# Diagonal unit of block 1 moved ahead of its pair unit in a symmetric adjacency-attention kernel

## The chip, the cores and the metric

The kernel runs on one core of one Trainium2 chip. The time is device microseconds of one execution; a verdict on a change goes by the median of several. Four engines compute: TensorE (PE), VectorE (DVE), ScalarE (ACT) and GpSimd (POOL). SyncE (SP) issues the DMAs. Each works through its own instructions in the order in which they are written and meets the others only at semaphores.

## The reference

```python
y = jnp.linalg.norm(x, axis=-1, keepdims=True)       # x: 4096 x 128
A = x @ x.T / (y @ y.T) * b                          # cosines, 4096 x 4096
A = jnp.tanh(A / 8.0) * 8.0
A = jnp.exp(A) * A_shape                             # adjacency mask, not symmetric
A = A / jnp.sum(A, axis=-1, keepdims=True)
x1 = (A @ x) @ W.T + bias
out = layernorm(x + x1)                              # over the 128 features, eps 1e-5
```

## The kernel before, in words

The 4096 rows are cut into 8 blocks of 512. Before masking, exp(8 tanh(cos/8)) is symmetric, so only the 36 block pairs (a, k) with k <= a are computed. Each is a unit; a diagonal unit has k = a and one mask tile ("D"), a pair unit has k < a and two ("D" and "X"), since the same exponentials are masked once for the rows of each block. The list `places` sets the order of the units: (0,0), (1,0), (1,1), (2,0), (2,1), (2,2), (3,0) and so on, with (6,6) last.

The program of every engine is one loop over steps g. In step g PE computes the cosines of unit g into the PSUM tile S in two halves of six 512-column matmuls (`cosines`, L994; three float16 products stand for one float32 product). ACT turns each half into tanh (L538) and exp (L540). DVE multiplies with the mask tile M in place (`masked_X` L796, `masked_D` L805). Half h of the next unit's cosines may overwrite S only when both masks of that half are done. One step later PE multiplies the masked D tile with the projected values and adds up in the PSUM bank accD; the X tile has to be turned first (`turned`, L1016, into the two banks of the PSUM tile TZ), is split into float16 parts XH (ACT L547) and XL (DVE L811), and two steps later goes into the bank accX. When the last unit of a block row is through, DVE copies accD into `acc` (`add_D`, L828); until then PE may not begin the next block row in accD (`s_acc`). The pair and diagonal units of rows 0 and 1 take the D tile in float32 (`whole_D`, L1029). From row 2 on POOL splits it into DH (L435) and DL (L442), and PE uses these with the split values vH and vL (`high_D` L1043 and L1045, `low_D` L1051). In 12 later units (`QUEUED`) the X tile is split on ACT and POOL and turned by DMA.

Every block J needs preparation before its first use: the sums of squares and norms of its rows; the scaled rows turned by PE (`transpose_x`, L966) and split into xhi (ACT L496) and xlo (DVE L674); and the values x times W (`project`, L956), copied by ACT into v (L502) for blocks 0 to 2. Blocks 0 and 1 are prepared at the start. The table `PREP` gives the step for each of the others; there PE writes the turned rows into bank 0 of TZ and the projection into bank 1. The sums of squares of blocks 3 and 4 are on DVE (L692), those of 5 to 7 on POOL (L397, L402); DVE then computes the norms of blocks 3 to 7 in a chain of small operations (`rest_of_norms`, L725 to L741) and their largest (`largest_norm`). PE sums it (L1086), `common_scale` makes one factor f from it (L774 to L782), and the values are split with f: vH on ACT (`value_high`, L510) and vL on DVE (`value_low`, L681). All three blocks' worth is done in step 2.

The order of the first DMAs is written out by hand; a ring of 9 buffers M0 to M8 holds the mask tiles.

Of the kernel before, what the change touches and what calls it, by code (L numbers as in the profile page):

```python
# [5 lines left out]
def adj_attention_layernorm(nc, x, xt, adj, wt, bias, b, out):  # L6
# [7 lines left out]
    C = 4  # L14
# [11 lines left out]
    with ctx:  # L26
# [156 lines left out]
        places = [(a, k) for a in range(NB) for k in range(a + 1) if (a, k) != (NB - 2, NB - 2)]  # L183
        places.append((NB - 2, NB - 2))
        units = []
        tiles = 0
# [67 lines left out]

        PREP = {1: 2, 3: 3, 6: 4, 10: 5, 15: 6, 21: 7}
        SCALED = {1: 2, 2: 3, 5: 4, 9: 5, 14: 6, 20: 7}
# [28 lines left out]
        def _(sp):  # L285
# [45 lines left out]
            load_x(5)  # L331
            load_xt(1)
            load_x(3)
            load_x(6)
            load_x(4)
            load_x(7)
            load_X(units[1])
            load_D(units[1])
            load_xt(2)
            load_D(units[2])  # L340
            load_xt(3)
            sp.dma_start(biasb[:, :], bias.rearrange("(o n) -> o n", o=1).to_broadcast([P, D])).then_inc(s_bias, 16)
            for g in range(UNITS):
                if g + 3 in PREP and PREP[g + 3] > 3:
                    load_xt(PREP[g + 3])
                load_X(unit(g + 3))
                load_D(unit(g + 3))
                turn_by_queue(units[g])
# [21 lines left out]
        def _(pool):  # L370
# [57 lines left out]
            def parts_D(t):  # L428
                if t.d >= 2:
                    pool.wait_ge(s_aggD, t.g - 1)  # L430
                for h in range(2):
# [12 lines left out]
                    if t.queued and h == 1:  # L444
                        low_queued(t, 1)

            for J in range(LATER, NB):
                sums_of_squares(J)
                if J == LATER:
                    scaled(FIRST)  # L450
            for g in range(UNITS):
# [26 lines left out]
        def _(act):  # L478
# [5 lines left out]
            def sums_of_squares(J):  # L484
                act.wait_ge(s_x[J], 16)
                for m in range(C * J, C * J + (C if J == 1 else 2)):
                    done = nc.scalar.activation(junk[:, m % C, :], xrow[:, m, :], ACT.Square,
                                                accum_out=ssq[:, m:m + 1])
                done.then_inc(s_ssqA, 1)
# [100 lines left out]
            for g in range(UNITS):  # L590
                t, p1 = units[g], unit(g - 1)
                for h in range(2):
# [10 lines left out]
                    if t.queued and h == 1:  # L603
                        high_queued(t, 1)
                        high_D(t)
                    if g in PREP and g > 1 and h == 0:
                        J = PREP[g]
                        operand(J, TZ[:, 0, :])
                        value_high(J, by_chunk(TZ[:, 1, :]))
                        if J == LASTBLOCK:  # L610
                            value_whole(J, TZ[:, 1, :].rearrange("p (c n) -> p c n", n=D))
                if g == 0:
                    value(0, TZ[:, 0, :])
                if g == 1:
                    value(1, TZ[:, 1, :])
                    operand(2, TZ[:, 0, :])
                    value(2, TZ[:, 1, :])
                if g == 2:
                    for J in range(3):
                        value_high(J, v[J][:, :, 0:F])  # L620
# [34 lines left out]
        def _(dve):  # L655
# [64 lines left out]
            def rest_of_norms():  # L720
                rest = slice(C * ROOTS, NC)
                i32 = mybir.dt.int32
                dve.wait_ge(s_ssqV, C * (LATER - ROOTS))
                dve.wait_ge(s_sqP, 4 * (NB - LATER))
# [150 lines left out]
            for g in range(STEPS):  # L875
# [12 lines left out]
                for h in range(2):  # L888
# [17 lines left out]
                    if g == 0 and h == 0:  # L906
                        sums_of_squares(3)
                if g == 0:
                    largest_weight()
                    sums_of_squares(4)  # L910
                if g == 1:
# [3 lines left out]
                    largest_norm()  # L915
                if g == 2:
                    for J in range(3):
                        value_low(J, v[J][:, :, 0:F])
                    restored()
# [28 lines left out]
        def _(pe):  # L948
# [36 lines left out]
            def cosines(t):  # L985
                p1 = unit(t.g - 1)
                pe.wait_ge(s_lo, t.a + 1)
                for c in range(C):
                    if c % 2 == 0 and p1 is not None:
                        pe.wait_ge(s_mD, 2 * p1.g + c // 2 + 1)  # L990
                        if p1.pair:
                            pe.wait_ge(s_mX, 2 * p1.q + c // 2 + 1)
# [6 lines left out]
            def turned(t, k):  # L999
# [3 lines left out]
                if n >= 2:  # L1003
                    pe.wait_ge(s_LX, n - 1)
                if k < 2 and t.g in PREP:
                    pe.wait_ge(s_lo, PREP[t.g] + 1)
                    if t.g == 1:
                        pe.wait_ge(s_v, 3)
                    else:
                        pe.wait_ge(s_vL, PREP[t.g] + 1)  # L1010
                    if PREP[t.g] == LASTBLOCK:
                        pe.wait_ge(s_vN, 1)
# [69 lines left out]

            def sum_of_norms():
                pe.wait_ge(s_gmax, 2)
                pe.wait_ge(s_lo, 2)
                nc.tensor.matmul(accX[:, 0:1], ones[:, :], gmax[:, :], start=True, stop=True) \  # L1086
                    .then_inc(s_gsum, 1)
# [39 lines left out]
            for g in range(UNITS):  # L1127
# [5 lines left out]
                if g == 0:  # L1133
                    pe.wait_ge(s_wc, 3)
                    project(0, TZ[:, 0, :])
                    project(1, TZ[:, 1, :])
                    sums_of_weights()
                if g == 1:
                    whole_D(p1)
                if g in PREP:  # L1140
                    J = PREP[g]
# [68 lines left out]
```

## Time and profile before

| | us |
|---|---|
| median of 3 runs | 329.14 (329.08 to 329.64) |
| the profiled execution | 330.48 |
| its span in the trace | 328.8 |
| PE busy | 315.9 (96%) |
| DVE busy | 248.9 (76%) |
| ACT busy | 256.2 (78%) |
| POOL busy | 277.6 (84%) |

The span goes from the first to the last recorded instruction. A matmul's recorded duration (0.38 us for 512 float16 columns) reaches over the start of the next one, which comes 0.215 us after its own start. So sums here are made from start to start, and an idle time that a row shows in brackets is counted from the modelled end. All 40 slices of the span have the clock row PEclk at 9 tenths or more.

### The profile page before, as it was taken

How to read it: one execution, taken by the hardware profiler on the slowest of the kernel's cores; microseconds unless marked ns; L12 is line 12 of the kernel's file. 1: busy time of each engine (PE TensorE's matmuls, PEld its weight loads, DVE VectorE, ACT ScalarE, POOL GpSimd, SP SyncE). 2: the span in 40 equal slices, each digit the busy share in tenths (PEclk: the TensorE clock that was granted, in tenths of full speed). 3: DMA queues.
4: the chain of work that ended last, by engine and by line, in shares of the span. 5: the costliest groups of instructions: out<-in, count | busy, mean ns of one | idle time of the engine just before them, and what ended most of it. 6: DMA issues, size and time to landing. Idle time of an engine off the chain costs nothing.

```text
span 328.8 us, 4800 instructions
## 1 busy us (share of the span) xinstructions
PE 315.9 (96%) x1626; PEld 169.4 (52%) x1626; DVE 248.9 (76%) x391; ACT 256.2 (78%) x428; POOL 277.6 (84%) x200
## 2 busy tenths in 40 slices
PE   6979999999999999999999999989999999999994
PEld 5535545555555445545555455444545455464564
DVE  4799986679647876479769378696677778888786
ACT  6757969667876978687869669787968769787695
POOL 2371189989999999999999999999999978979845
PEclk9999999999999999999999999999999999999999
DMA  6999973799379559999569998699999999655007
GB/s 182 394 415 416 402 285 66 187 419 383 67 196 422 150 107 400 238 400 360 171 127 410 211 376 320 157 324 305 288 331 286 365 287 358 152 196 106 3 3 254
DMA packets 63480, 86.43 MB, mean 263 GB/s; under 512 B 51552, under 2 KB 52320, under 8 KB 55264
## 3 DMA queue, kind: packets, MB, share of 16 engines
q1 hardware_dynamic: 63312, 86.06, 80.0%
q8 instruction: 13, 0.21, 0.2%
q14 instruction: 11, 0.09, 0.1%
q10 hardware_dynamic: 144, 0.07, 0.1%
HBM read 71.43 MB, written 2.10 MB: 224 GB/s over the span
## 4 chain that ended last, share of the span: by engine, by line
PE 50%; POOL 23%; DVE 9%; ACT 6%; issue 5%; DMA 4%; SPq 2%; POOLq 0%; DVEq 0%; ACTq 0%
PE S L994 14%; POOL DL L442 12%; PE accX L1070 5%; PE accX L1069 5%; PE accD L1051 5%; POOL DH L435 5%; PE accD L1043 5%; PE TZ L1016 5%; PE accD L1045 5%; PE accX L1080 4%; DMA M<-in_adj 4%; DVE M L805 4%; POOL XSL L425 4%; ACT S L538 2%; ACT S L540 2%
## 5 line engine op out<-in xcount | busy, mean ns | idle before, releaser
L442 POOL TENSOR_TENSOR DL<-M,DH 128x1024 f16<-128x1024 f32 x64 | 135.9, 2133 | 3.2
L538 ACT ACTIVATE S<-S,scale 128x1024 f32<-128x1024 f32 x72 | 78.5, 1090 | 51.1 <-PE S L994 48.9
L796 DVE SCALAR_TENSOR_TENSOR M<-S,M 128x1024 f32<-128x1024 f32 x56 | 68.3, 1219 | 47.2 <-ACT S L540 47.0
L805 DVE SCALAR_TENSOR_TENSOR M<-S,M 128x1024 f32<-128x1024 f32 x72 | 87.6, 1216 | 12.2 <-ACT S L540 12.1
L540 ACT ACTIVATE S<-S 128x1024 f32<-128x1024 f32 x72 | 72.6, 1008 | 2.3
L435 POOL CAST DH<-M 128x1024 f16<-128x1024 f32 x52 | 54.0, 1038 | 13.2 <-DVE M L805 13.0
L994 PE MATMUL S<-xhi 128*128 128x512 f16 x140 | 53.2, 380 | 3.0 <-DVE M L805 2.9
L425 POOL TENSOR_TENSOR XSL<-M,XSH 128x1024 f16<-128x1024 f32 x24 | 51.3, 2139 | 3.4 <-ACT XSH L555 3.3
L994 PE MATMUL S<-xlo,xhi 128*128 128x512 f16 x140 | 53.1, 379 | 0.0
L994 PE MATMUL S<-xhi,xlo 128*128 128x512 f16 x140 | 53.1, 379 | 0.0
L1043 PE MATMUL accD<-DH,vH 128*128 128x512 f16 x128 | 48.6, 379 | 1.9 <-POOL DH L435 1.9
L1045 PE MATMUL accD<-DH,vL 128*128 128x512 f16 x128 | 48.5, 379 | 0.0
L1069 PE MATMUL accX<-XH,vH 128*128 128x512 f16 x112 | 42.4, 379 | 0.0
L1070 PE MATMUL accX<-XH,vL 128*128 128x512 f16 x112 | 42.4, 379 | 0.0
L811 DVE TENSOR_TENSOR XL<-TZ,XH 128x512 f16<-128x512 f32 x64 | 41.0, 682 | 1.9 <-ACT XH L547 1.8
L547 ACT ACTIVATE XH<-TZ 128x512 f16<-128x512 f32 x64 | 34.8, 596 | 9.6 <-PE TZ L1016 9.5
L1016 PE MATMUL TZ<-ident,M 128*128 128x128 f32 x256 | 33.6, 274 | 0.0
L1016 PEld LDWEIGHTS TZ<-ident,M 128*128 128x128 f32 x256 | 29.7, 141 | 6.7 <-issue 0.6
L1051 PE MATMUL accD<-DL,vH 128*128 128x512 f16 x128 | 32.8, 379 | 0.0
L1080 PE MATMUL accX<-XL,vH 128*128 128x512 f16 x112 | 28.7, 379 | 0.0
L555 ACT ACTIVATE XSH<-M 128x1024 f16<-128x1024 f32 x24 | 25.3, 1054 | 0.0
L994 PEld LDWEIGHTS S<-xhi 128*128 128x128 f16 x140 | 13.7, 98 | 22.4 <-DVE M L805 8.8
(137 smaller groups left out, 357.9 us busy)
## 6 DMA issues: line engine op xcount, KB each, us to landing
M<-in_adj SPq DMA_DIRECT2D x64, 1024.0 KB, 8.6
xrow<-in_x SPq DMA_DIRECT2D x8, 256.0 KB, 9.2
xT<-in_xt SPq DMA_DIRECT2D x8, 256.0 KB, 9.3
out<-xrow SPq DMA_DIRECT2D x7, 256.0 KB, 2.1
XH<-XSH SPq DMA_TRANSPOSE x12, 5.2
XL<-XSL SPq DMA_TRANSPOSE x12, 4.3
out<-xrow SPq DMA_DIRECT2D x3, 64.0 KB, 1.9
wrow<-in_wt SPq DMA_DIRECT2D x1, 64.0 KB, 3.7
```

The costliest lines, as they stand in the source:

```text
L425: nc.gpsimd.tensor_tensor(XSL[:, part, :], M[slot(t.tileX)][:, part, :], XSH[:, part, :], ALU.subtract).then_inc(s_XSL, 1)
L435: nc.gpsimd.tensor_copy(DH[t.d % 2][:, part, :], M[slot(t.tileD)][:, part, :]).then_inc(s_HDP, 1)
L442: nc.gpsimd.tensor_tensor(DL[t.d % 2][:, part, :], M[slot(t.tileD)][:, part, :], DH[t.d % 2][:, part, :], ALU.subtract).then_inc(s_LD, 1)
L538: nc.scalar.activation(half, half, ACT.Tanh, scale=scale[:, :]).then_inc(s_tanh, 1)
L540: nc.scalar.activation(half, half, ACT.Exp, scale=8.0).then_inc(s_E, 1)
L796: nc.vector.scalar_tensor_tensor(tile, S[:, part, :], PSCALE, tile, ALU.mult, ALU.mult) \
L805: nc.vector.scalar_tensor_tensor(tile, S[:, part, :], PSCALE, tile, ALU.mult, ALU.mult) \
L994: done = nc.tensor.matmul(S[:, c, :], left[:, C * t.k + c, :], flat(right[:, block_of(t.a), :]), start=n == 0, stop=n == 2)
L1016: done = nc.tensor.transpose(TZ[:, k % 2, P * c:P * c + P], M[slot(t.tileX)][:, c, P * k:P * k + P], ident[:, :])
L1043: nc.tensor.matmul(accD[:, :], vH[:, m, :], DH[t.d % 2][:, c, :], start=t.opens and c == 0, stop=False)
L1045: nc.tensor.matmul(accD[:, :], vL[:, m, :], DH[t.d % 2][:, c, :], start=False, stop=False)
L1069: nc.tensor.matmul(accX[:, :], vH[:, m, :], right, start=i == 0, stop=False)
```

## The change

The two units of block row 1 change places: (1,1) becomes unit 1, and (1,0) becomes unit 2. What goes with it:

- PE: the projection of block 1 moves from step 0 to step 1, behind the float32 product of unit 0. The turning of block 2 moves from step 1's end into the middle of the cosines of unit 1. The projection of block 2 moves to step 2 and goes into accX in place of TZ. Block 3 is prepared in step 5 in place of step 3.
- DVE: in step 0 both masks and `largest_weight` come ahead of the sums of squares of block 3. The sums of block 4 go from DVE to ACT, behind the exponentials of unit 1. The splitting of the values (vL) and `restored` go from step 2 to step 3.
- ACT: the copies of the values of blocks 1 and 2 follow their projections; vH goes to step 3.
- POOL: the scaling of block 2 stands ahead of all its sums.
- SP: the masks of unit 1 are loaded behind x blocks 5, 3 and 6; then come x blocks 7 and 4, the transposed block 1, the masks of unit 2 and the transposed block 2.
- The pair unit (1,0) is no longer followed by a diagonal unit, so its sum is no longer a `late` one.

```diff
         places.append((NB - 2, NB - 2))
+        places[1], places[2] = places[2], places[1]
...
-        PREP = {1: 2, 3: 3, 6: 4, 10: 5, 15: 6, 21: 7}
+        PREP = {1: 2, 5: 3, 6: 4, 10: 5, 15: 6, 21: 7}
...
             load_D(units[0])
             load_x(5)
-            load_xt(1)
             load_x(3)
             load_x(6)
+            load_D(units[1])
+            load_x(7)
             load_x(4)
-            load_x(7)
-            load_X(units[1])
-            load_D(units[1])
+            load_xt(1)
+            load_X(units[2])
+            load_D(units[2])
             load_xt(2)
-            load_D(units[2])
-            load_xt(3)
...
+            scaled(FIRST)
             for J in range(LATER, NB):
                 sums_of_squares(J)
-                if J == LATER:
-                    scaled(FIRST)
...
+                    if g == 2 and h == 0:
+                        value(2, accX[:, :])
...
                 if g == 1:
+                    sums_of_squares(4)
                     value(1, TZ[:, 1, :])
                     operand(2, TZ[:, 0, :])
-                    value(2, TZ[:, 1, :])
-                if g == 2:
+                if g == 3:
                     for J in range(3):
                         value_high(J, v[J][:, :, 0:F])
...
                     if g == 0 and h == 0:
-                        sums_of_squares(3)
+                        largest_weight()
                 if g == 0:
-                    largest_weight()
-                    sums_of_squares(4)
+                    sums_of_squares(3)
...
-                if g == 2:
+                if g == 3:
                     for J in range(3):
                         value_low(J, v[J][:, :, 0:F])
                     restored()
...
                 for c in range(C):
+                    if t.g == 1 and c == 2:
+                        pe.wait_ge(s_v, 1)
+                        transpose_x(2, TZ[:, 0, :])
...
             def sum_of_norms():
+                pe.wait_ge(s_v, 3)
...
                     project(0, TZ[:, 0, :])
-                    project(1, TZ[:, 1, :])
                     sums_of_weights()
                 if g == 1:
                     whole_D(p1)
-                if g in PREP:
+                if g == 1:
+                    project(1, TZ[:, 1, :])
+                if g == 2:
+                    project(2, accX[:, :])
+                if g in PREP and g > 1:
```

The order on PE from the projection of block 0 (TZ<-wcT,xT0) to the float32 product of unit 0 (accD<-M0,v0) and what follows it, the first row of each piece of work, before and then now; xT1 belongs to the projection of block 1, xs0 to the turning of block 2:

```order
L956 MATMUL TZ<-wcT,xT0 128x128 [waits s_xt0,s_wc]
L956 MATMUL TZ<-wcT,xT1 128x128 [waits s_xt1]
L1093 MATMUL accD<-wabs,ones 128x128 [waits s_lo,s_ones,s_wc]
L994 MATMUL S<-xhi 128x512 [waits s_mD,s_lo]
L994 MATMUL S<-xhi 128x512 [waits s_mD]
L1029 MATMUL accD<-M0,v0 128x512 [waits s_mD,s_wmax,s_v]
L966 MATMUL TZ<-ident,xs0 128x128 [waits s_xsP,s_v,s_lo]
```

```order
L957 MATMUL TZ<-wcT,xT0 128x128 [waits s_xt0,s_wc]
L1098 MATMUL accD<-wabs,ones 128x128 [waits s_lo,s_ones,s_wc]
L998 MATMUL S<-xhi 128x512 [waits s_mD,s_lo]
L967 MATMUL TZ<-ident,xs0 128x128 [waits s_xsP,s_v]
L998 MATMUL S<-xhi 128x512 [waits s_mD]
L1033 MATMUL accD<-M0,v0 128x512 [waits s_mD,s_wmax,s_v]
L957 MATMUL TZ<-wcT,xT1 128x128 [waits s_xt1]
```

The projection of block 1 went behind the float32 product, and the turning of block 2 stands between the two halves of the cosines.

The order on DVE from the second mask of unit 0 (M0) on, each kind of row once, before (s_x4 marks the squares of block 4; M2 and M1 are the X and D masks of unit 1) and then now (xlo is block 2's, M1 the only mask of unit 1, M3 and M2 those of unit 2):

```order
L805 SCALAR_TENSOR_TENSOR M0<-S,M0 128x1024 [waits s_E]
L753 TENSOR_REDUCE wmax<-accD 128x1 [waits s_wsum]
L692 ISA squares,ssq<-xrow 128x128 [waits s_ssqV,s_x4]
L796 SCALAR_TENSOR_TENSOR M2<-S,M2 128x1024 [waits s_M2,s_E]
L805 SCALAR_TENSOR_TENSOR M1<-S,M1 128x1024 [waits s_M1,s_E]
L674 TENSOR_TENSOR xlo<-TZ,xhi 128x512 [waits s_hi]
L828 COPY acc<-accD 128x512 [waits s_aggD]
L725 TENSOR_REDUCE ssq<-acc 128x12 [waits s_sqP,s_ssqV]
L749 TENSOR_REDUCE gmax<-norm 128x1 [waits s_gmax]
L805 SCALAR_TENSOR_TENSOR M3<-S,M3 128x1024 [waits s_M3,s_E]
```

```order
L807 SCALAR_TENSOR_TENSOR M0<-S,M0 128x1024 [waits s_E]
L693 ISA squares,ssq<-xrow 128x128 [waits s_x3]
L807 SCALAR_TENSOR_TENSOR M1<-S,M1 128x1024 [waits s_M1,s_E]
L675 TENSOR_TENSOR xlo<-TZ,xhi 128x512 [waits s_hi]
L830 COPY acc<-accD 128x512 [waits s_aggD]
L727 TENSOR_REDUCE ssq<-acc 128x12 [waits s_sqP,s_ssqA,s_ssqV]
L751 TENSOR_REDUCE gmax<-norm 128x1 [waits s_gmax]
L798 SCALAR_TENSOR_TENSOR M3<-S,M3 128x1024 [waits s_M3,s_E]
L807 SCALAR_TENSOR_TENSOR M2<-S,M2 128x1024 [waits s_M2,s_E]
```

The chain of the norms stood behind four masks of a pair unit and ahead of two of a diagonal one; now it stands behind two and ahead of four.

The order on DVE from the second masks of unit 3 (M5 and M4) now; before, the three vL operations stood ahead of the first masks of unit 3:

```order
L798 SCALAR_TENSOR_TENSOR M5<-S,M5 128x1024 [waits s_E]
L807 SCALAR_TENSOR_TENSOR M4<-S,M4 128x1024 [waits s_E]
L813 TENSOR_TENSOR XL0<-TZ,XH0 128x512 [waits s_HX] x2
L682 SCALAR_TENSOR_TENSOR vL<-v0,f,vH 128x4x127 [waits s_vH]
L682 SCALAR_TENSOR_TENSOR vL<-v1,f,vH 128x4x127 [waits s_vH]
L682 SCALAR_TENSOR_TENSOR vL<-v2,f,vH 128x4x127 [waits s_vH]
L789 TENSOR_SCALAR restore<-restore,grow 128x129 [waits s_id,s_rows]
L830 COPY acc<-accD 128x512 [waits s_aggD]
```

The last row is `add_D` of block row 1, which now has the vL operations straight ahead of it.

## Rows read from the trace of the kernel before

**Rows 1.** Windows: stretch, length, busy (count) of PE, PEld, DVE, ACT, POOL; clock; DMA
```profile
20.00:50.00 30.00, 29.75 (x141) 16.34 (x140) 27.55 (x51) 22.97 (x29) 11.21 (x12) 1.00 0.91 366
82.00:320.00 238.00, 236.01 (x1222) 122.65 (x1221) 178.64 (x247) 191.50 (x318) 223.08 (x139) 1.00 0.79 246
```

**Rows 2.** Timeline of PE: start, duration, idle before it in brackets
```profile
9.85 0.63 PE L978 MATMUL S<-xlo,xhi 128*128 128x512 f16 x1
13.11 1.05 PE L956 MATMUL TZ<-wcT,xT 128*128 128x128 f32 x8
14.70 1.16 PE L956 MATMUL TZ<-wcT,xT 128*128 128x128 f32 x8 [0.53 <-DMA xT<-in_xt]
15.69 0.39 PE L1093 MATMUL accD<-wabs,ones 128*128 128x128 f32 x2
...
19.28 0.39 PE L994 MATMUL S<-xhi 128*128 128x512 f16 x1 [1.90 <-DVE M L805]
...
35.88 0.60 PE L966 MATMUL TZ<-ident,xs 128*128 128x128 f32 x4
36.32 1.06 PE L956 MATMUL TZ<-wcT,xT 128*128 128x128 f32 x8
37.21 3.60 PE L1029 MATMUL accD<-M,v 128*128 128x512 f32 x8
40.65 0.38 PE L1069 MATMUL accX<-XH,vH 128*128 128x512 f16 x1
...
44.09 0.39 PE L994 MATMUL S<-xhi 128*128 128x512 f16 x1 [0.25 <-DVE M L805]
...
47.13 0.38 PE L1043 MATMUL accD<-DH,vH 128*128 128x512 f16 x1
```

**Rows 3.** The chain that ended last: start, duration, piece of work
```profile
9.17 13.18 DMA M<-in_adj
127.60 2.59 PE S L994 x12
```

**Rows 4.** Timeline of DVE
```profile
14.02 1.23 DVE L805 SCALAR_TENSOR_TENSOR M<-S,M 128x1024 f32<-128x1024 f32 x1 [0.16 <-ACT S L540]
15.36 0.29 DVE L692 CUSTOM_DVE_ANT_0 squares<-xrow 128x128 f32<-128x128 f32 x1
...
15.91 1.11 DVE L692 CUSTOM_DVE_ANT_0 squares<-xrow 128x128 f32<-128x128 f32 x1
...
18.00 1.21 DVE L805 SCALAR_TENSOR_TENSOR M<-S,M 128x1024 f32<-128x1024 f32 x1
...
26.44 0.68 DVE L828 COPY acc<-accD 128x512 f32<-128x512 f32 x1
...
30.09 1.22 DVE L805 SCALAR_TENSOR_TENSOR M<-S,M 128x1024 f32<-128x1024 f32 x1
...
35.51 2.06 DVE L681 SCALAR_TENSOR_TENSOR vL<-v,f,vH 128x508 f16<-128x508 f32 x3
37.48 0.28 DVE L787 TENSOR_SCALAR restore<-restore,grow 128x129 f32<-128x129 f32 x1
```

**Rows 5.** Timeline of ACT
```profile
15.02 1.01 ACT L540 ACTIVATE S<-S 128x1024 f32<-128x1024 f32 x1
15.94 0.59 ACT L502 ACTIVATE v<-TZ 128x508 f32<-128x508 f32 x1
17.41 1.09 ACT L538 ACTIVATE S<-S,scale 128x1024 f32<-128x1024 f32 x1 [0.88 <-PE S L994]
```

**Rows 6.** Timeline of POOL
```profile
15.80 1.08 POOL L411 TENSOR_TENSOR xs<-xrow,rn 128x512 f32<-128x512 f32 x1
...
44.09 1.04 POOL L435 CAST DH<-M 128x1024 f16<-128x1024 f32 x1 [0.26 <-DVE M L805]
45.21 2.13 POOL L442 TENSOR_TENSOR DL<-M,DH 128x1024 f16<-128x1024 f32 x1
```

**Rows 7.** Timeline of PE in step 6
```profile
63.82 0.39 PE L1043 MATMUL accD<-DH,vH 128*128 128x512 f16 x1 [0.48 <-POOL DH L435]
```

More of the change, by code:

```diff
@@ L331, in _ @@
             load_x(5)
-            load_xt(1)
             load_x(3)
             load_x(6)
+            load_D(units[1])
+            load_x(7)
             load_x(4)
-            load_x(7)
-            load_X(units[1])
-            load_D(units[1])
+            load_xt(1)
+            load_X(units[2])
+            load_D(units[2])
             load_xt(2)
-            load_D(units[2])
-            load_xt(3)
             sp.dma_start(biasb[:, :], bias.rearrange("(o n) -> o n", o=1).to_broadcast([P, D])).then_inc(s_bias, 16)
             for g in range(UNITS):
-                if g + 3 in PREP and PREP[g + 3] > 3:
+                if g + 3 in PREP and PREP[g + 3] > 2:
                     load_xt(PREP[g + 3])
@@ L485, in sums_of_squares @@
                 act.wait_ge(s_x[J], 16)
-                for m in range(C * J, C * J + (C if J == 1 else 2)):
+                for m in range(C * J, C * J + (2 if J in (0, 2) else C)):
                     done = nc.scalar.activation(junk[:, m % C, :], xrow[:, m, :], ACT.Square,
@@ L722, in rest_of_norms @@
                 i32 = mybir.dt.int32
-                dve.wait_ge(s_ssqV, C * (LATER - ROOTS))
+                dve.wait_ge(s_ssqV, C)
+                dve.wait_ge(s_ssqA, 4)
                 dve.wait_ge(s_sqP, 4 * (NB - LATER))
@@ L1004, in turned @@
                     pe.wait_ge(s_LX, n - 1)
+                if k < 2 and t.n == 0:
+                    pe.wait_ge(s_lo, 3)
+                    pe.wait_ge(s_v, 2)
                 if k < 2 and t.g in PREP:
                     pe.wait_ge(s_lo, PREP[t.g] + 1)
[L1007 to L1010, printed above, removed]
+                    pe.wait_ge(s_vL, PREP[t.g] + 1)
                     if PREP[t.g] == LASTBLOCK:
```

## The prediction, as it was put on record before the changed kernel ran

> **What bounds the kernel now.** I read the windows first. PE is busy 236.0 of the 238 us from 82 to 320, and POOL 223.1 [rows 1]. So what PE is late at 80 us stays in the time; at most about 2 us of small waits could swallow it. Then the timeline of PE for the waits near the start, since the change touches steps 0 to 5 only. A bracket is idle time from the modelled end; matmuls start 0.215 us apart (twelve in 2.59 [rows 3]), so 0.17 is added to count from start to start. There are four such waits up to step 5: for the transposed block 1 (0.53+0.17 = 0.70), for the second mask of unit 0 (1.90+0.17 = 2.07), for a mask in step 4 (0.25+0.17 = 0.42), and some 0.1 around the projection at 14.70, which ends 0.99 after its start where others take 0.89 [rows 2]. Sum 3.3 us. In step 6 PE waits once more, for POOL, 0.48+0.17 = 0.65 [rows 7]. Last, DVE, ACT and POOL, for the durations of the chain that I lay out below: I let the new order run, with the durations of the rows.
>
> **Durations.** PE, start to start: half a cosine 1.30, a turning 0.44 (35.88 to 36.32), a projection 0.89 (36.32 to 37.21), a float32 product 3.44 (37.21 to 40.65) [rows 2]. A mask 1.22, the next one 1.13 after its start; 0.07 from its end to PE. ACT makes half a unit's exponentials in 2.04, and 2.13 pass until the data are there (the second exp ends at 15.02+1.01 = 16.03, the copy of v starts at 15.94 [rows 5]).
>
> **Step 0 and 1.** What goes: the wait for the transposed block 1 (0.70), and most of the 2.07, since the squares stood ahead of the second mask of unit 0 and made it start at 18.00 although its exponentials were there at 16.03 [rows 4, 5]. What comes: PE is through with the projection and the weight sums at 13.11+0.89+0.23 = 14.23 and finds the first mask not done; that ends at 14.02+1.23 = 15.25, so the cosines start at 15.32, a new wait of 1.09. First half to 16.62, turning of block 2 to 17.05, second mask 16.06+1.23+0.07 = 17.36 (wait 0.31), second half to 18.65, float32 product to 22.09, projection of block 1 to 22.98, last result 0.16 later at 23.14.
>
> The masks of unit 1 don't come late. The last of the first loads (5.56 MB behind each other) landed at 9.17+13.18 = 22.35 [rows 3]; the transposed block 1 (2.56 MB) just ahead of 14.70 [rows 2]. That is 0.39 MB per us, so mask tile M1, now 3.81 MB deep, lands at 17.9, the transposed block 1 (4.56 MB) at 19.8, and block 2's (6.81 MB) at 25.6, when PE asks for it (25.57). It may be 0.9 late at no cost, since PE waits behind it anyway.
>
> The four squares of block 3 lie now at 17.2 beside POOL's sums. One took 1.11 while POOL's operation of 15.80 to 16.88 ran, 0.29 without [rows 4, 6]: it ended 0.14 after POOL's. From that alone the four take 0.9 to 4.4 us. Even then both masks of unit 1 are done at 24.1, and PE, ACT and DVE need them from 22.98 and 24.27. Cost 0. The squares of block 4 on ACT begin at 20.9; they are four operations of a quarter of the width of the v copy (0.59 [rows 5]), so of 0.15 to 0.59 each: at 0.3 they end at 22.1, ahead of 23.14, and at most 0.1 late. The scaling on POOL at 9.6 delays nobody.
>
> **Step 2, the chain of the norms.** ACT copies v of block 1 and xhi of block 2 after 23.14, xhi is there at 24.24. DVE, idle since 22.2, makes xlo (24.27), add_D (24.87) and the norms. From add_D to the next mask took 30.09-26.44 = 3.65 [rows 4], so the masks of unit 2 start at 28.52. They are four, where before it were two: D of the first half ends at 28.52+1.13+1.22 = 30.87, of the second at 33.13. PE has finished cosines (25.57), projection (26.46), product of unit 1 (29.90) and the sum of norms at 30.04. Waits: 30.04 to 30.94, 0.90; then 32.23 to 33.20, 0.97. f is ready at 33.6.
>
> **Step 3 and 4, the values.** PE: second half to 34.49, turnings to 35.38, product of unit 2 to 38.82, turnings to 39.71, first half of unit 4 to 41.00, second half (its mask ends at 40.58) to 42.30, turnings to 43.19. Now it asks for accD, so for add_D of unit 2. DVE: masks of unit 3 at 34.60 and 35.73, XL, masks at 38.23 and 39.36, XL to 41.69, then vL x3 (35.51 to 37.48, 1.97) and restored (0.2), add_D 43.86 to 44.54. ACT's vH come just ahead (41.1 to 42.3). So far a wait of 43.19 to 44.60, 1.4 us.
>
> But vL reads v and vH, both in SBUF, and POOL now works beside it: the second D mask of unit 3 ends at 40.58, POOL's DH starts at 40.64 and DL 1.12 later, at 41.76, for 2.13 [rows 6]. Before, vL ran at 35.5, when POOL had nothing to do (its DH of 44.09 is the second of unit 3; from 20 to 50 it is busy 11.2 of 30 us [rows 1, 6]). The trace shows no vL beside a DL. Bounds: nothing (the mask at 18.00 took 1.21 beside POOL, but it reads one input from PSUM [rows 4]) and the whole of a DL, 2.1 us, as the square shows it, which also has both inputs in SBUF. I take 2.1, since the square is the nearest row: the first vL gets in at 41.69, DL is next, the second vL starts at 44.4. add_D ends at 46.6, PE's wait is 3.5.
>
> The Trainium skill (SBUF — State Buffer, "Who interferes with whom") says so in general: a DVE instruction with two SBUF inputs and a GpSimd instruction that reads SBUF exclude each other, and the one that starts first keeps the ports to its end. The square's 1.11 agrees; by this rule the second vL loses the whole DL.
>
> **The sum.** Waits up to PE's high_D of unit 3: 1.09+0.31+0.90+0.97+3.5 = 6.8, before 3.3: 3.5 us lost. The work is the same, only block 3's preparation (1.33) comes in step 5, where DVE and ACT have a diagonal unit's load; after it PE is 3.5 behind in all. In step 6 PE asks for POOL's DH of unit 5 3.5 later, and POOL (by my chain at the same 63.8 as before) is ready: the 0.65 goes. Net 3.5-0.65 = +2.8 us. From step 7 on all engines stand to each other as before, only later. The profiled span becomes 328.8+2.8 = 331.6, its execution (1.7 above the span) 333.3. The median of the runs lay 1.34 below the profiled execution; the same difference gives 329.14+2.8 = 331.9.
>
> **Rivals.** (1) Nothing holds vL up: the wait in step 4 is 1.4, the sum 1.4-0.65 = +0.7, 329.8. For it: no row shows vL itself held; against: the square.
> (2) The new order is not slower, but faster: DVE's lead decides. If DVE left the norms 0.9 us earlier than my 28.52 (the point is 27.6, when PE asks for the mask at 30.04), both waits in step 3 (1.87) would go, vL would end ahead of POOL's DL, and of the last wait nothing would be left: 1.4 against 3.3 before and 0.65 on top, -2.5, 326.6. Against it: DVE's chain hangs on the projection of block 1, behind 3.44 us of product, and 3.65 of norms are dependent operations that nothing shortens.
> (3) Later waits absorb some: the 2 us of idle time from 82 to 320 [rows 1]. With case 1's 0.7 that gives no change, 329.1 to 329.6. Against: a wait in a loop PE, ACT, DVE, PE moves with PE.
> (4) The wait of 3.5 us drops PE's clock. The granted clock is 1.00 in every window [rows 1], with waits up to 1.90; but a matmul of 512 columns took 0.63 at 9.85 and 0.38 later [rows 2], so the lower level (1.2 GHz) shows in durations. At worst the 9.85 us up to that row repeat at the lower level and half of them is lost, 4.9; at least nothing. Taking the middle, 2.4 us more: 334.3.
>
> **Chances.** My forecast 0.50 (331.9, own range 331.2 to 332.7); case 1 0.20; case 2 0.10; case 3 0.12; case 4 0.08. A measurement of this kernel tells 0.2% (0.66 us) from no change; case 1 lies on that edge, 0.12 of it slower and 0.08 the same. So slower 0.70, same 0.20, faster 0.10. The range goes from 328.6 (case 3) to 333.4 and leaves out cases 2 and 4.
>
> **What would show it.** Right: PE waits of about 1.1 ahead of the cosines of unit 1, 0.9 and 1.0 in step 3 for masks, and 3.5 ahead of high_D of unit 3, released by add_D; a group vL x3 of about 4 us in place of 2.06 beside a DL; no wait for POOL's DH in step 6; step 7 starting at 70.1 in place of 67.3. Wrong: if vL x3 takes 2.0 (case 1); if DVE reaches the masks of unit 2 by 27.6 (case 2); if matmuls behind 46.7 take 0.63 (case 4); if step 7 starts late, but the end does not (case 3).

## The result, and the profile after

| | before | after |
|---|---|---|
| median, us | 329.11 (4 runs, 328.68 to 329.64) | 333.24 (4 runs, 333.18 to 335.18) |
| ratio, 95% interval | | 1.0139 (1.0114 to 1.0163) |
| span of the profiled execution | 328.8 | 331.5 |
| PE busy | 315.9 | 315.9 |
| DVE, ACT, POOL busy | 248.9, 256.2, 277.6 | 248.8, 257.5, 278.4 |

The change makes the kernel slower. The forecast was 331.9, with a range to 333.4: the median lies 1.3 us above the forecast, and the ratio, applied to 329.14, gives 333.7, just outside the range. The interval leaves no doubt that it is slower. The busy times are almost those of before, so the loss is waiting, or the same instructions at another clock. The busy times and the clock row on the page of after:

```profile
PE 315.9 (95%) x1626; PEld 169.3 (51%) x1626; DVE 248.8 (75%) x383; ACT 257.5 (78%) x436; POOL 278.4 (84%) x200
...
PEclk9999979999999999999999999999999999999999
```

Before, the clock row had 9 in every slice. Now the sixth slice has 7. The windows around it, of after (length; busy time and count of PE, PEld, DVE, ACT, POOL; granted clock; DMA share; GB/s), and the long stretch behind:

```profile
45.00:46.00 1.00, 1.00 (x3) 0.38 (x4) 1.00 (x2) 0.79 (x1) 0.00 (x0) 0.50 0.71 295
46.00:47.00 1.00, 1.00 (x3) 0.30 (x2) 1.00 (x2) 0.96 (x1) 0.00 (x0) 0.50 0.28 115
47.00:48.00 1.00, 1.00 (x4) 0.39 (x3) 1.00 (x3) 0.10 (x1) 0.80 (x1) 0.50 0.08 33
...
82.00:320.00 238.00, 235.96 (x1217) 121.96 (x1216) 179.39 (x247) 191.48 (x308) 224.51 (x139) 1.00 0.81 250
```

A granted clock of 0.50 is the lower level, 1.2 GHz. From 82 to 320 PE is busy 235.96 of 238 us, where it was 236.01 [rows 1]: nothing was given back there. What goes before it is in the timeline of PE, of after (start, duration; in brackets the idle time before and who ended it):

```profile
8.25 1.04 PE L976 MATMUL S<-xhi 128*128 128x512 f16 x4 [0.69 <-ACT xhi L495]
...
13.80 0.38 PE L998 MATMUL S<-xhi 128*128 128x512 f16 x1 [1.24 <-DVE M L807]
...
24.69 1.16 PE L957 MATMUL accX<-wcT,xT 128*128 128x128 f32 x8 [0.58 <-DMA xT<-in_xt]
...
29.38 0.38 PE L998 MATMUL S<-xhi 128*128 128x512 f16 x1
...
31.60 0.39 PE L998 MATMUL S<-xhi 128*128 128x512 f16 x1 [0.76 <-DVE M L807]
...
44.97 0.59 PE L1047 MATMUL accD<-DH,vH 128*128 128x512 f16 x1 [3.26 <-DVE vL L682]
45.35 0.63 PE L1049 MATMUL accD<-DH,vL 128*128 128x512 f16 x1
...
47.91 0.55 PE L1049 MATMUL accD<-DH,vL 128*128 128x512 f16 x1
48.30 0.38 PE L1073 MATMUL accX<-XH,vH 128*128 128x512 f16 x1
...
69.96 0.38 PE L998 MATMUL S<-xhi 128*128 128x512 f16 x1
```

Two things are to be seen. The long wait forecast ahead of `high_D` of unit 3 is there, 3.26 us. And behind it the matmuls of 512 columns take 0.63 and start 0.43 apart until 48.30; before, `high_D` of this unit began with 0.38 [rows 2], and 0.215 lies between the starts at that level. Eight matmuls lose 3.33 - 8 x 0.215 = 1.6 us. The row names vL as what ended the wait; `add_D` (44.19 + 0.68 = 44.87) came after it and is what PE waited for last. The cause of the wait is on DVE, beside POOL. DVE of after, then POOL of after:

```profile
26.93 1.22 DVE L798 SCALAR_TENSOR_TENSOR M<-S,M 128x1024 f32<-128x1024 f32 x1
...
38.95 1.28 DVE L813 TENSOR_TENSOR XL<-TZ,XH 128x512 f16<-128x512 f32 x2
40.15 3.93 DVE L682 SCALAR_TENSOR_TENSOR vL<-v,f,vH 128x508 f16<-128x508 f32 x3
...
44.19 0.68 DVE L830 COPY acc<-accD 128x512 f32<-128x512 f32 x1
```

```profile
39.10 1.04 POOL L435 CAST DH<-M 128x1024 f16<-128x1024 f32 x1 [0.38 <-DVE M L807]
40.22 2.65 POOL L442 TENSOR_TENSOR DL<-M,DH 128x1024 f16<-128x1024 f32 x1
```

The three vL took 2.06 before [rows 4] and 3.93 now, and POOL's DL lies in the middle of them, itself 0.5 longer than its 2.13 [rows 6]. One line of the view of that source line, of after (ns, shortest, median and longest), shows that a single one of the three paid, and the timeline of DVE from 40.95 to 41.10 that it was the second:

```profile
L682 DVE SCALAR_TENSOR_TENSOR vL<-v,f,vH x3: 740/741/2616, 40.1 to 43.3; 128x508 f16<-128x508 f32 x3
...
40.80 2.62 DVE L682 SCALAR_TENSOR_TENSOR vL<-v,f,vH 128x508 f16<-128x508 f32 x1
```

The first vL had begun at 40.15; DL, issued at 40.22, went in behind it, and the second vL took 2.62 us, 1.88 more than 0.74. `add_D`, which PE waits for, stands behind all three. A drop to 0.50 for some 3.3 us makes a mean clock of 0.995 over the run; three of the four runs of after have that, the fourth (335.18) has 0.986.

### The profile page after: what moved, and what is told of

It reads as the page before. It is cut to its first block, busy times and chain, and to the rows that moved or that the text cites. A ratio compares the mean times of both kernels' runs of the same rounds, so it can differ in the third digit from the quotient of the medians.

```text
span 331.5 us, 4797 instructions
## 1 busy us (share of the span) xinstructions
PE 315.9 (95%) x1626; PEld 169.3 (51%) x1626; DVE 248.8 (75%) x383; ACT 257.5 (78%) x436; POOL 278.4 (84%) x200
## 4 chain that ended last, share of the span: by engine, by line
PE 60%; POOL 20%; DVE 8%; ACT 7%; issue 5%; POOLq 0%; ACTq 0%; DVEq 0%
PE S L998 17%; POOL DL L442 10%; PE accD L1047 6%; PE accD L1055 5%; PE accD L1049 5%; PE TZ L1020 5%; PE accX L1074 5%; PE accX L1084 5%; PE accX L1073 5%; POOL DH L435 4%; POOL XSL L425 3%; DVE M L807 3%; ACT S L537 3%; ACT S L539 2%; DVE M L798 1%
## 5 line engine op out<-in xcount | busy, mean ns | idle before, releaser
L1047 PE MATMUL accD<-DH,vH 128*128 128x512 f16 x128 | 49.5, 387 | 4.8 <-DVE vL L682 3.3
L1049 PE MATMUL accD<-DH,vL 128*128 128x512 f16 x128 | 49.4, 386 | 0.0
```

Source lines behind the costliest of these rows:

```text
L1047: nc.tensor.matmul(accD[:, :], vH[:, m, :], DH[t.d % 2][:, c, :], start=t.opens and c == 0, stop=False)
L1049: nc.tensor.matmul(accD[:, :], vL[:, m, :], DH[t.d % 2][:, c, :], start=False, stop=False)
```

## The experiments

All were run with the kernel before beside them on the same chip, whose medians were 329.16, 329.05 and 329.05 in the three groups. "Ratio" is against that.

Two theories stood at the start. One: the loss is one overlap, DL of unit 3 beside vL, with the drop of the clock that follows from it; the rest of the new order costs nothing. Its rival: the rest, the waits for masks in steps 1 and 3, costs too. Beside them stood the question of what the profile of before is worth, since its execution (330.48) lies outside the times of the other runs.

**The kernel before again** (b_again: no edit).

> The kernel before, unchanged, profiled a second time. The profiled execution of the changed kernel came through its first step 1.4 us earlier than that of before (block 0's projection at 11.73 against 13.11), because its matmuls went over to 0.38 us at 8.25 instead of 12.25. Theory 1: when TensorE's clock rises at the start is chance and has nothing to do with the change. Then this profile can show an early rise too, with a span of about 327.4 and a projection near 11.7, and its time stays 329.1. Rival: the change brings the early rise. Then the projection of block 0 is at 13.1 again and the span 328.8.

Measured: 329.35 (10 runs, 328.09 to 330.55), ratio 0.9994 (0.9971 to 1.0017). The profiled execution has a span of 327.7, 1.1 less than the first profile of the same program. PE of this run:

```profile
7.92 1.04 PE L975 MATMUL S<-xhi 128*128 128x512 f16 x4 [0.69 <-ACT xhi L496]
...
13.53 1.16 PE L956 MATMUL TZ<-wcT,xT 128*128 128x128 f32 x8 [1.47 <-DMA xT<-in_xt]
...
17.67 0.39 PE L994 MATMUL S<-xhi 128*128 128x512 f16 x1 [1.47 <-DVE M L805]
...
66.24 0.38 PE L994 MATMUL S<-xhi 128*128 128x512 f16 x1
```

The cosines of unit 0 start with four matmuls in 1.04. In the profile on which the prediction rests they ran at 0.63 each and 0.43 apart, at 9.85 and until 12.25. So the profiled execution of before is one in which the higher clock (2.4 GHz) came late, and it cost less than the 1.9 us that the matmuls lost, since the wait for the transposed block 1 was 0.53 [rows 2] in place of 1.47. The granted clock in the windows says 1.00 for both there; only the durations tell, and they are those that stand beside 0.50 in after. The Trainium skill (TensorE: Matmul & The Clock Gate, "Part 1: The HAM clock gate") says that the number of slow matmuls at a kernel's start differs from run to run of the same kernel; this pair of traces agrees, with eight matmuls of 512 columns more in one than in the other.

What follows: the profile of after (8.25, 1.04) has the early start, and belongs beside this one, 327.7. The spans then differ by 331.5 - 327.7 = 3.8 us, 0.3 of it because the cosines of unit 0 began 0.33 later in the one run, a start that lies between 7.73 and 8.29 in the profiles here with the early start.

**DL of unit 3 waits for vL** (a_dl_waits).

```diff
+                    if t.g == 3 and h == 1:
+                        pool.wait_ge(s_vL, 3)
                     nc.gpsimd.tensor_tensor(DL[t.d % 2][:, part, :], M[...][:, part, :],
```

> The changed kernel, with one wait more: POOL's second DL of unit 3 starts only when the three vL operations are done. Theory 1 (POOL's operation and a vL with both inputs in SBUF exclude each other, and the long wait of PE behind it lowers the clock): vL x3 takes 2.0 us in place of 3.93, PE's wait ahead of high_D of unit 3 falls from 3.4 to about 1.5, its eight matmuls take 0.38 in place of 0.63, the granted clock stays 1.00: 1.9 + 1.6 us less than the changed kernel, 329.7. Rival 2 (vL is late by ACT's vH): vL x3 stays at 3.9, time 333.2. Rival 3 (the clock falls by chance or by the earlier waits): 1.9 less only, 331.3, with the clock at 0.50 somewhere between 40 and 50.

Measured: 329.48 (10 runs, 329.34 to 330.31), ratio 1.0009 (0.9999 to 1.0020), span 327.7. PE, DVE and POOL of this run:

```profile
42.88 0.38 PE L1049 MATMUL accD<-DH,vH 128*128 128x512 f16 x1 [1.39 <-DVE vL L684]
...
39.93 2.06 DVE L684 SCALAR_TENSOR_TENSOR vL<-v,f,vH 128x508 f16<-128x508 f32 x3
...
42.13 2.13 POOL L444 TENSOR_TENSOR DL<-M,DH 128x1024 f16<-128x1024 f32 x1 [2.21 <-DVE vL L684]
```

vL is back at 2.06, the wait of PE fell from 3.26 to 1.39, its matmuls take 0.38 again, and the span is 3.8 us shorter than that of after, at a price on POOL that nobody waits for. One overlap of 1.9 us made the difference: 1.9 us of waiting and, through the clock, 1.6 us more (the remaining 0.3 is the start: this run's first cosines began at 7.81, not 8.25). The mean clock of all ten runs is 0.998 or more. The first theory holds, to what these runs can tell; what is left of the new order differs from the kernel before by 0.09% with an interval that just includes nothing.

**PE kept at work during the wait** (a_filler: 15 matmuls that nobody reads, ahead of `high_D` of unit 3).

```diff
+                if g == 4:
+                    pe.wait_ge(s_g, 1)
+                    for n in range(15):
+                        nc.tensor.matmul(accX[:, :], xhi[:, 0, :], flat(xhi[:, block_of(0), :]), start=True, stop=True)
```

> The changed kernel, with 15 more matmuls of 512 float16 columns into accX, whose results nobody reads, between the turnings of unit 3 and its high_D: 3.2 us of work laid into PE's wait of 3.4. Theory 1: vL x3 stays 3.93 and high_D starts at about 45 as before, but PE doesn't stand still, so the clock stays 1.00 and the eight matmuls take 0.38: 1.6 us less than the changed kernel, 331.6. Rival 3 (the clock falls by chance): it falls here too, 333.2. If fillers cost time by themselves, it is over 333.2.

Measured: 332.0 (5 runs, 331.41 to 333.31), ratio 1.0084 (1.0054 to 1.0113). PE of this run and DVE beside it:

```profile
43.15 3.40 PE L1172 MATMUL accX<-xhi 128*128 128x512 f16 x15
46.58 0.38 PE L1047 MATMUL accD<-DH,vH 128*128 128x512 f16 x1
...
41.75 3.93 DVE L682 SCALAR_TENSOR_TENSOR vL<-v,f,vH 128x508 f16<-128x508 f32 x3
```

vL is as slow as in after, and PE gets to `high_D` no sooner, but it had not stood still, and `high_D` runs at 0.38. This profiled run is again one with the late start (span 331.4, everything 1.6 later); three of the five runs had spans of 329.7 to 330.3 at a clock of 1.00. The three like runs of after had 331.4 to 331.5, so this is 1.1 to 1.8 us less; the medians of all runs, 332.0 and 333.24, are 1.2 apart. No run of the five has a mean clock under 0.997, and what is missing in the profiled one lies in its last 2.4 us, behind PE's last matmul. So the 1.6 us read from the timeline come from PE standing still, not from the overlap as such.

**add_D ahead of vL** (a_add_first).

```diff
-                if p2 is not None and p2.closes and 0 < p2.g < UNITS - 1:
+                if p2 is not None and p2.closes and 2 < p2.g < UNITS - 1:
...
                 if g == 3:
+                    add_D(units[2])
                     for J in range(3):
```

> The changed kernel, with add_D of unit 2 ahead of the three vL operations on DVE, at the end of step 3 instead of the start of step 4. PE's high_D of unit 3 then waits for the first vL only. Theory 1: add_D is done at 40.8; the first vL stands at 40.75, beside the DL that began at 40.22, and is held until 42.35, so high_D starts at about 42.6 in place of 44.97; a wait of 1.1 us doesn't lower the clock: 2.4 + 1.6 less, 329.2. Rival 2 (no exclusion): the first vL ends at 41.4, high_D starts at 41.55, 328.2.

Measured: 330.61 (10 runs, 330.29 to 332.32), ratio 1.0047 (1.0030 to 1.0064), span 329.0. PE:

```profile
42.99 0.39 PE L1048 MATMUL accD<-DH,vH 128*128 128x512 f16 x1 [1.24 <-DVE vL L682]
...
47.36 1.26 PE L1021 MATMUL TZ<-ident,M 128*128 128x128 f32 x8 [0.74 <-DVE XL L813]
```

A miss by 1.4 us: the clock stays up, but vL is still held (3.47 us), and DVE, late by it, delays the next XL. The time on DVE is not saved by letting PE go first; half of it comes back 4 us later as a wait for XL.

**Closing the remaining waits.** Three kernels on top of a_dl_waits. a_hi_dl puts `operand(2)` on ACT ahead of the squares of block 4; a_front also puts the copy of v of block 2 behind both exponentials; a_front_add also takes `add_D` ahead of vL, as above.

```diff
# a_hi_dl
                 if g == 1:
+                    operand(2, TZ[:, 0, :])
                     sums_of_squares(4)
                     value(1, TZ[:, 1, :])
-                    operand(2, TZ[:, 0, :])
# a_front: that and
-                    if g == 2 and h == 0:
+                    if g == 2 and h == 1:
                         value(2, accX[:, :])
```

> As the kernel in which POOL's DL waits for vL (329.5), and on ACT, in step 1, xhi of block 2 comes ahead of the squares of block 4 and of the copy of block 1's values. Theory 1 (DVE's chain of norms and masks is late because xhi stands behind the projection of block 1): DVE's xlo of block 2 starts at about 21.2 in place of 22.7, the masks of unit 2 start 1.45 us earlier, those of its second half then wait for their exponentials (28.5), and PE's wait for the last of them falls from 0.93 to about 0.3: 0.65 us less, 328.8. Rival (DVE's lateness costs nothing): 329.5.

> As the last kernel, and the copy of block 2's values on ACT comes behind both halves of unit 2's exponentials in place of between them; it waits there for a projection that waits for a transfer. Theory 1: the second exponentials end at about 27.0 in place of 28.5, PE does not wait at all in step 3: 0.95 us less than with the DL wait alone, 328.5, under the kernel before (329.2) by 0.2%. Rival: as there, 329.5.

> As the last kernel, and add_D of unit 2 ahead of the three vL on DVE. Theory 1: PE's high_D of unit 3 waits for the first vL only and starts 1.3 us earlier, but two pieces later PE stands before the turnings of unit 3, which need XL of that unit; DVE is busy without a gap there, and its XL is not earlier. So the wait moves and nearly nothing is won: 328.4. Rival (PE's wait at high_D is worth what it lasts): 327.1.

| | median, us | ratio | span |
|---|---|---|---|
| a_hi_dl | 329.58 | 1.0006 (0.9988 to 1.0023) | 327.9 |
| a_front | 329.22 | 1.0008 (0.9985 to 1.0031) | 327.0 |
| a_front_add | 329.25 | 1.0001 (0.9984 to 1.0019) | 328.3, late start |

PE of a_hi_dl, then of a_front, then of a_front_add:

```profile
24.87 1.16 PE L959 MATMUL accX<-wcT,xT 128*128 128x128 f32 x8 [0.83 <-DMA xT<-in_xt]
...
31.12 0.39 PE L1000 MATMUL S<-xhi 128*128 128x512 f16 x1 [0.23 <-DVE M L809]
...
42.97 0.38 PE L1049 MATMUL accD<-DH,vH 128*128 128x512 f16 x1 [1.67 <-DVE vL L684]
```

```profile
38.05 0.39 PE L1000 MATMUL S<-xhi 128*128 128x512 f16 x1 [0.29 <-DVE M L809]
...
42.06 0.38 PE L1049 MATMUL accD<-DH,vH 128*128 128x512 f16 x1 [1.66 <-DVE vL L684]
```

```profile
39.74 0.39 PE L1001 MATMUL S<-xhi 128*128 128x512 f16 x1 [0.29 <-DVE M L809]
...
46.57 1.25 PE L1023 MATMUL TZ<-ident,M 128*128 128x128 f32 x8 [0.75 <-DVE XL L815]
```

The 0.76 of step 3 shrinks to 0.23 and then goes, as meant; each time the wait turns up further on, at `high_D` (1.39 before, now 1.67) or, when add_D goes first, at XL. The expected 328.8, 328.5 and 328.4 were all missed, by 0.7 to 0.9, and none of the three is told apart from the kernel before. From the masks of unit 3 on (32.18 in a_front, 33.88 in a_front_add) DVE works without a gap until 45 us and beyond, and PE meets it wherever it asks next; a wait taken out ahead of that moves the meeting place only. One run of a_front, not the profiled one, took 332.38 at a mean clock of 0.993: a drop of the clock also came in an order whose longest profiled wait is 1.66, and why is open.

**The second mask of unit 0 first, in the kernel before** (b_masks_first: one part of the change alone, DVE's masks and `largest_weight` ahead of the squares of block 3, and block 4's squares on ACT).

```diff
                     value(2, TZ[:, 1, :])
+                    sums_of_squares(4)
...
                     if g == 0 and h == 0:
-                        sums_of_squares(3)
+                        largest_weight()
                 if g == 0:
-                    largest_weight()
-                    sums_of_squares(4)
+                    sums_of_squares(3)
```

> The kernel before with one part of the change alone: both masks of unit 0 and the largest weight ahead of the sums of squares of block 3, and those of block 4 on ACT, behind the value copies of step 1. Order of the units, loads and projections as before. Theory 1: PE's wait for the second mask (1.6 to 2.1 us) goes, but the D mask of unit 1 lands at 21.3 to 22.4 us as before and PE then waits for its masks; what is left is 0.2 to 1.0 us, 328.6. Rival (the wait was worth what it lasted): 327.3.

Measured: 329.06 (12 runs, 328.83 to 329.71), ratio 0.9998 (0.9985 to 1.0010). PE, then DVE, and the same mask in b_warm, a kernel without this edit (below) whose profile has the early start:

```profile
17.34 0.39 PE L995 MATMUL S<-xhi 128*128 128x512 f16 x1 [0.49 <-DVE M L807]
...
21.01 1.23 DVE L807 SCALAR_TENSOR_TENSOR M<-S,M 128x1024 f32<-128x1024 f32 x1 [0.74 <-DMA M<-in_adj]
```

```profile
20.99 1.23 DVE L805 SCALAR_TENSOR_TENSOR M<-S,M 128x1024 f32<-128x1024 f32 x1 [0.87 <-DMA M<-in_adj]
```

The 1.90 ahead of these cosines [rows 2] is down to 0.49. This profiled run is one with the late start, and its span, 327.4, is 1.4 below the late one of before (328.8). Not all of that is the edit's: at these cosines it is 1.94 ahead of before, 0.7 of it because PE did not wait for the transposed block 1, and 0.5 is lost again in small gaps up to 34.41. The median doesn't move, though. The mask of unit 1 shows why: it waits for its tile and starts at 21.01 here, and at 20.99 and 21.07 in b_warm and b_pool_set, two early runs without the edit. PE starts the second half of its cosines of step 4 at 42.64, 42.63 and 42.72 in these three. So with an early start the transfer sets the pace, edit or not, and what the edit can save is a part of what a late start costs. No early run of this kernel itself was profiled; that its runs scatter less (0.9 us over 12) goes with it.

**Which work of POOL holds vL** (b_pool_tt and b_pool_set: the kernel before, with an operation of POOL put beside its vL in step 2; what it writes is overwritten before use).

```diff
# b_pool_tt
+                    pool.wait_ge(s_vH, 1)
+                    nc.gpsimd.tensor_tensor(DL[1][:, 0:2, :]..., xrow[:, 0:8, :], xrow[:, 0:8, :], ALU.subtract)
# b_pool_set
+                    pool.wait_ge(s_vH, 1)
+                    nc.gpsimd.memset(DL[1][:, 0:2, :], 0.0)
+                    nc.gpsimd.memset(DL[1][:, 2:4, :], 0.0)
```

> The kernel before, where POOL stands idle while the three vL run (2.06 us), with one more POOL operation that reads two SBUF operands of 1024 columns and writes DL, as its own DL does, released by the first vH; its result is overwritten later. Theory 1 (the two engines exclude each other where both read SBUF twice): the POOL operation lasts about 2.1, and vL x3 takes 3.5 to 4.0 in place of 2.06. Rival 2 (in the changed kernel something else held vL): 2.06.

> The same place in the kernel before, but POOL writes DL with two memsets of 1024 columns each and reads nothing. Theory 1 in its narrow form (only POOL's reads collide with vL's second SBUF input): vL x3 stays 2.06. Theory 1 in a wide form (any POOL operation holds vL up): vL x3 is longer by as much as the memsets lie beside it.

One run each: 330.38 and 329.16. POOL and DVE of b_pool_tt, then of b_pool_set:

```profile
34.17 1.89 POOL L457 TENSOR_TENSOR DL<-xrow 128x1024 f16<-128x1024 f32 x1
...
34.69 3.23 DVE L684 SCALAR_TENSOR_TENSOR vL<-v,f,vH 128x508 f16<-128x508 f32 x3
```

```profile
33.60 0.95 POOL L457 MEMSET DL<- 128x1024 f16 x1
34.48 0.95 POOL L458 MEMSET DL<- 128x1024 f16 x1
...
34.14 2.06 DVE L684 SCALAR_TENSOR_TENSOR vL<-v,f,vH 128x508 f16<-128x508 f32 x3
```

In b_pool_tt vL is there at 34.69 and gets through only when POOL's operation ends, at 34.17 + 1.89 = 36.06: 3.23 - 2.06 = 1.17 lost, where 1.4 to 1.9 were expected, since vL came that much into POOL's operation. Beside two memsets, which read nothing, it takes 2.06. The Trainium skill (SBUF — State Buffer, "Who interferes with whom") says that a DVE instruction with two SBUF inputs contends with a GpSimd instruction that reads SBUF and not with one that only writes; both runs agree. The two times are single and prove nothing; the durations are read within one run each.

**More matmuls ahead of the first work** (b_warm on the kernel before, a_warm on a_front_add).

```diff
-    WARM = 9
+    WARM = 11
...
-            pe.wait_ge(s_id, 7)
+            pe.wait_ge(s_id, 3)
```

> The kernel before, with PE's unread first matmuls starting 0.7 us earlier, as soon as the identity is there, and 11 of them in place of 9, so that they end where they ended. Theory 1 (the time of a run depends on when PE's clock goes over to the upper level, and the start of activity moves that): the median falls by 0.3 to 0.6, to 328.5 to 328.8, since part of an early start is lost to a transfer here. Rival (the instant is chance): 329.05.

> The last version of the changed kernel (POOL's DL waits for vL, xhi first, values of block 2 behind the exponentials, add_D ahead of vL) with the same earlier first matmuls. Theory 1: this order has no transfer to wait for at the start, so it keeps the whole 0.65: 328.6 in place of 329.25. Rival: 329.25.

b_warm: 328.9 (12 runs, 328.56 to 329.49), ratio 0.9994 (0.9983 to 1.0006). a_warm: 328.47 (12 runs, 328.07 to 329.86), ratio 0.9986 (0.9974 to 0.9998). PE of b_warm:

```profile
1.73 5.06 PE L951 MATMUL S<-ident 128*128 128x128 f32 x22 [1.73 <-POOL ident L374]
...
8.27 1.04 PE L975 MATMUL S<-xhi 128*128 128x512 f16 x4 [0.69 <-ACT xhi L496]
```

PE starts at 1.73 in place of 2.41. The spans of b_warm's twelve runs lie between 326.8 and 327.8, where the ten of b_again went from 326.4 to 328.8: it looks as if the late starts were gone (one run was profiled, and it is early; a_warm's twelve spans go from 326.3 to 328.1, so this is not shown), the early runs are not faster, and the median, expected at 328.5 to 328.8, does not move by what can be measured. a_warm, expected at 328.6, is the one version with an interval below 1, by 0.14% in the middle, less than the 0.2% that this measurement was said to tell. It is the best kernel found, and no more than level with the one before.

## Why the prediction was wrong in size, and right in direction

Its steps against the trace of after, each wait with 0.17 added as in the prediction:

| step | forecast | measured |
|---|---|---|
| ahead of the cosines of unit 1 | 1.09 | 1.41 |
| between their halves | 0.31 | about 0.2 |
| transposed block 2 | 0 | 0.75 |
| first mask of unit 2 | 0.90 | 0.1 |
| second mask of unit 2 | 0.97 | 0.93 |
| `high_D` of unit 3 | 3.5 | 3.43 |
| sum | 6.8 | 6.8 |
| three vL beside DL | 2.0 + 2.1 | 3.93 |
| wait for DH in step 6 | goes | gone |
| start of step 7 | 70.1 | 69.96 |
| span | 331.6 | 331.5 |

**What was right.** The place and the price of the overlap, which carried the forecast against case 1 (0.20): the one neighbouring row, the square held by POOL [rows 4, 6], was the right one to size vL by. Case 2 (0.10) failed, but less than clearly: DVE left the norms at 26.93, ahead of the 27.6 at which that case was to begin, because the product of unit 0 and the projection of block 1 began 1.6 earlier than in the forecast's chain (17.04 for 18.65, 20.47 for 22.09). But that point moves with PE, which came to the mask at 29.12 + 0.14 = 29.26 and not 30.04; it lies at 26.8, so DVE just missed it, and of the first wait in step 3 0.1 was left. The second stayed: two more masks, 1.13 each, stand ahead of it, and PE's half of the cosines takes only 1.30. The case had counted both waits and the end of vL with them. Case 3 (0.12) failed: 235.96 busy of 238, as before.

**Two misses**, the transfer and the first mask, cancel. The transposed block 2 was put at 25.6 on both sides, asked for and landed; PE came for it at 23.9, 1.6 us sooner than forecast, and it landed at 24.7. "It may be 0.9 late at no cost" held, in the sense that the mask behind it was hardly waited for.

**The step that failed is case 4, the clock.** The drop behind the long wait was given 0.08 and left out of the sum, where it counted as nothing, and of the range. It is in the profile of after, where it measured 1.6 us, and all four of its runs have a mean clock of 0.995 or less. The bounds from the rows, 0 and 4.9, were sound; the measured 1.6 lies between them, below the 2.4 that the case had taken. The argument for 0.08 was that waits up to 1.90 had left the clock at 1.00, and that says nothing about one of 3.5.

**A second error hid it in the spans**, the base. The profile of before was an execution with the late start of the higher clock, its span 1.1 above that of b_again. The prediction saw that the execution lay 1.34 above the median, and took it for a mere offset in place of asking which row made it. So 331.6 against 331.5 looks perfect because the base was 1.1 too high and the clock's 1.6 was missing. For the median the base was the measured 329.14, nothing cancelled, and the 1.3 showed. With b_again as the base the sum reads: waits 6.8 and 0.1 of small gaps, against 1.64 + 1.62 + 0.42 and 0.6 to 0.7 of small gaps (at 14.53, 30.92, 32.01 and 34.80, where matmuls start 0.1 to 0.2 late without a bracket), so 2.6 more; the wait in step 6, 0.50 + 0.17, gone; the clock, 1.6; together +3.5. From the first cosines of unit 0 to step 7 PE took 69.96 - 8.25 = 61.71 against 66.24 - 7.92 = 58.32, +3.4. The forecast of the waits, +3.5, was thus 0.9 too high as well, since the late start had made the waits of before look small (3.3 in place of 4.3). So of the forecast's +2.8 us, 0.9 was too much and the 1.6 was missing, which gives the +3.5; the medians lie 4.1 apart (329.14 and 333.24), with an interval of 3.8 to 5.4, and no row shows where the rest is.

The first wait of after, 1.41 and not 1.09, comes from the same base. Between the halves of the cosines of unit 0 PE turns a block, 0.69 at the late clock in before (11.56 to 12.25) and 0.44 in after (9.99 to 10.43), while ACT and DVE need the same time for the mask in both. So PE came to the mask about 0.2 earlier than the forecast had it; the other 0.1 is that its matmul began 0.15 and not 0.07 after the mask's end.

What stays open is when a standstill brings the clock down. Its length alone does not say: behind PE's last matmul the clock of a_front was still granted at 1.00 when the run ended 4.3 us later, and in b_pool_set it was at 0.50 within 2.9 us. One run of after, 335.18 at a mean clock of 0.986, lost more than the profiled one, by that clock. So 1.6 is what one wait of 3.26 us cost in the profiled execution, and not a fixed price.

## What to carry to other kernels

When an operation moves, look at what the other engines do at its new time: here a DVE operation of 0.74 us with two SBUF inputs met a 2.1 us operation of POOL, PE's wait behind it grew by 1.9, and the clock nearly doubled the damage; one added wait on the engine with time to spare took 3.8 us back. A wait longer than any that the trace shows at full clock is to be priced with the slower clock in the sum, not beside it. And if the profiled execution lies outside the run times, first find the row that makes it different, before its span is used as the base.

## What the runs showed of the hardware that was not expected

- PE standing still for 3.26 us was followed by eight matmuls, 3.3 us, at a granted clock of 0.50; in the profiled executions waits of 1.39 to 1.90 were followed by none. With matmuls in place of the wait, nobody reading them, `high_D` ran at 0.38.
- The start of the higher clock shifts from run to run of the same program, here by eight matmuls of 512 columns. The granted clock of the windows does not show it, the durations do (0.63 or 0.38). It made 1.1 us between two spans of the kernel before, whose ten runs in one group went from 328.09 to 330.55.
- POOL's DL, issued 0.07 after the first vL, went in ahead of the second: the engines took turns between instructions, though the next vL was ready. So the first vL cost DL 0.5, and DL cost the second vL 1.9.
- Two inputs of a DVE operation in SBUF are not the only case. In after, POOL's scaling of block 2 came to lie at 9.75 to 10.79, and the small `tensor_scalar` beside it that makes wcT from one tile and one column, at 10.05, took 0.82 in place of 0.29 (before, at 9.92). "The scaling on POOL at 9.6 delays nobody" held for PE, since the mask that it waited for hung on ACT's exponentials as well (12.38, the mask began at 12.44), but not for DVE.
